# Transposes of an attention tile and the copies of their chunks, three steps behind its scores instead of two

## The chip, the cores and the metric

The kernel runs on one core of one Trainium2 chip. The metric is the device time of one execution in microseconds (us). Each engine of the core (TensorE, VectorE, ScalarE, GpSimd, SyncE for DMA issues) runs its own instructions in the order in which they stand in its program; they wait for each other through semaphores.

## The reference

Two branches of one layer, on x of shape 2 x 1024 x 128, joined by a gated residual:

```python
xn = _layernorm(x, axis=-1)
s = attention(xn, W_Q, W_K, W_V, W_O)          # 16 heads of 64, causal
g = _silu(moe_ffn(xn, gate_w, gate_b, w1, b1, w2, b2))   # 64 experts, top 3, hidden 512
x = x + s * g
```

The attention takes scores[C, c] = k . q for 1024 x 1024 rows of each batch and head, masks what lies above the diagonal, divides by 8, takes the softmax, multiplies with v and sums the heads through W_O. The expert branch routes every token to three of 64 experts, runs each expert on its tokens (matmul, GELU, matmul), and adds the three results with their gates.

## The kernel before

The 16 heads go in 8 pairs. A pair has 32 items: item t is batch `b = t // 16`, row tile `i = (t % 16) // 2` and head `h = t % 2` of the pair. Row tile i has 128 rows and, being causal, i + 1 blocks of 128 columns. So the items of a batch grow from one block to eight, and then the next batch begins again with one.

The work of a pair stands in 32 steps, and each of TensorE, ScalarE and VectorE runs through the same steps. In step s:

- TensorE makes the scores of item s (two f16 matmuls for each run of up to 512 columns, and a mask matmul for the diagonal) into `ps_s[s % 2]`, lines 618 to 621. They wait for the exponential of item s - 2, which frees that buffer.
- VectorE takes the row minimum (line 1047; k carries the factor -1/8, so the minimum is the largest score), and ScalarE the exponential into `probs` (line 787), which has four slots.
- TensorE transposes the blocks of an earlier item into `ps_t` (line 633). Up to four blocks make a chunk. Items of one to four blocks have one chunk, items of five to eight have two. Chunks alternate between two `ps_t` buffers, so a chunk waits for the copy of the chunk two before it.
- The copies to `probsT`: the last chunk of an item by ScalarE (`chunk`, line 806), the first of two by VectorE (`first_chunk`, line 1062). On both engines the copy stands behind the exponential or minimum of the step.
- The rest comes from tables written by hand, one list of uses a step: `rsum` (reciprocal row sums spread out by transposes, line 661), `pv` (probsT times v, line 682), `out` (times W_O, line 690), q, k and v of the next head pair (lines 575 and 579), and the experts: `tok`, `up`, `hidT`, `down` (lines 697, 701, 707, 714). Each use takes one of two `ps_m` buffers in turn. `rsum`, `pv` and `out` exist for each batch and half of its row tiles; those of batch 1, second half, `(1, 1)`, stand at the head of the next pair's steps. `pv` of (1, 1) reads what the transposes of items up to 31 left.

The tables are `FIRST` for pair 0, `SECOND` for pair 1, `MIDDLE` for pairs 2 to 6 (a hardware loop) and for what is left behind the last pair (kind "end"), and `FINAL` for pair 7. Step 2 of ScalarE also holds the GELUs of five expert pairs (line 872), behind the step's copy. In pair 7, step 11, the last `down` ends; from there GpSimd gathers the expert results in 48 indirect transfers (line 551). VectorE sums them a quarter at a time (`gather_sum`, lines 1018 and 1021) and joins them with the attention (`finish`, lines 1035 and 1038); where these stand is in `ENDING`:

```python
ENDING = {("last", 22): [("sum", 0)], ("last", 29): [("sum", 1)],
          ("end", 1): [("sum", 2), ("finish", 0), ("finish", 1)], ("end", 2): [("finish", 2)],
          ("end", 4): [("sum", 3), ("finish", 3)]}
```

Of the kernel before, what the change touches and what calls it, by code (L numbers as in the profile page):

```python
# [63 lines left out]
ITEMS = 2 * B * ROWS  # L64
MID_FFN, LAST_FFN = 5, 2
LAST = PAIRS - 1
SLOTS = 4
SPLIT_STEP = 19
PROLOGUE_USES = 6
PAST_END = 1 << 20  # L70
# [8 lines left out]
def chunk_plan():  # L79
# [9 lines left out]


MIDDLE = {
    1: [("rsum", 1, 1)], 2: [("pv", 1, 1)], 4: [("out", 1, 1), ("hidT", 0)], 5: [("q", 1, 0), ("q", 1, 1)],
    7: [("down", 0), ("hidT", 1)], 8: [("tok", 0)], 9: [("tok", 1), ("down", 1), ("hidT", 2)],
    10: [("hidT", 3)], 11: [("k", 1, 0), ("k", 1, 1)], 12: [("down", 2), ("down", 3)],
    13: [("hidT", 4), ("v", 1, 0)], 14: [("rsum", 0, 0), ("up", 0)], 15: [("pv", 0, 0)],
# [12 lines left out]
}  # L108

SECOND = {  # L110
    1: [("rsum", 1, 1)], 2: [("pv", 1, 1)], 4: [("out", 1, 1)], 5: [("q", 1, 0), ("q", 1, 1)],
    11: [("k", 1, 0), ("k", 1, 1)], 13: [("v", 1, 0)], 14: [("rsum", 0, 0)], 15: [("pv", 0, 0)],
    16: [("out", 0, 0), ("v", 1, 1)], 17: [("rsum", 0, 1)], 18: [("tok", 0)], 19: [("tok", 1), ("up", 0)],
# [55 lines left out]
def build(nc, x, wq, wk, wv, wo, gate_w, gate_b, w1, b1, w2, b2, out):  # L169
# [6 lines left out]
    with ExitStack() as ctx:  # L176
# [35 lines left out]

        probs = sb("probs", [P, SLOTS, S])
        row_min = sb("row_min", [P, 4])
# [14 lines left out]
        hidT = sb("hidT", [P, 2, HB, P])  # L229
# [327 lines left out]
        def _(pe):  # L557
# [45 lines left out]
            def body(p, kind):  # L603
# [20 lines left out]
                def transposes(p, t):  # L624
# [3 lines left out]
                    for c in range(i // GRP + 1):  # L628
# [3 lines left out]
                        for j in range(GRP * c, min(GRP * c + GRP, i + 1)):  # L632
                            last = pe.transpose(ps_t[n % 2][:, P * (j % GRP):P * (j % GRP) + P],  # L633
                                                probs[:, t % SLOTS, P * j:P * j + P], ident[:, :])
                        last.then_inc(t_ready, 1)
# [82 lines left out]
                for s in range(ITEMS):  # L718
                    if kind != "end":
                        scores(s)  # L720
                    if s < 2 and kind != "first":
                        transposes(p - 1, ITEMS - 2 + s)
                    if s >= 2 and kind != "end":
                        transposes(p, s - 2)
                    for use in steps.get(s, ()):
                        misc_use(use).then_inc(misc_ready, 1)

# [4 lines left out]
        def _(act):  # L732
# [42 lines left out]
            def body(p, kind):  # L775
                steps = PLAN[kind][0]

                def exponentials(t):
                    b, i, h = row_tile(t)
                    n = P * (i + 1)  # L780
                    act.wait_ge(min_ready, p * ITEMS + t + 1)
                    if t >= SLOTS:
                        act.wait_ge(t_ready, p * CHUNKS + CHUNK[t - SLOTS, row_tile(t - SLOTS)[1] // GRP] + 1)
# [67 lines left out]
                for s in range(ITEMS):  # L851
                    if kind != "end":
                        exponentials(s)
                    if s < 2 and kind != "first":
                        chunk(p - 1, ITEMS - 2 + s)
                    if s >= 2 and kind != "end":
                        chunk(p, s - 2)
                    if s == 0 and kind != "first":
                        widen(p - 1, 1, 1)
                    if s == GATE_STEP and kind == "first":  # L860
                        act.wait_ge(gate_diff, 1)
                        act.activation(gate[:, :, :], gate[:, :, :], ACT.Exp).then_inc(gate_exp, 1)
                    if s and s % 8 == 0 and kind != "end":
                        widen(p, (s - 8) // 16, (s - 8) // 8 % 2)
                    for e in GELUS.get(kind, {}).get(s, ()):
                        if e < MID_FFN:
                            for i in range(2):
                                act.wait_ge(misc_done[i], uses_before(p, kind, i))
                        else:
                            wait_misc_done(act, p, kind, ("up", e))  # L870
                        x_e = hid[:, e % MID_FFN, :]
                        act.activation(x_e, x_e, ACT.Gelu).then_inc(gelu_done, 1)
                    for use in steps.get(s, ()):
                        consume(use)
                    if s == SPLIT_STEP and kind not in ("last", "end"):

                        wait_misc_ready(act, p, kind, ("v", 1, 1))
                        high_weights(p + 1)
# [9 lines left out]
        def _(dve):  # L888
# [152 lines left out]
            def body(p, kind):  # L1041
# [76 lines left out]
                for s in range(ITEMS):  # L1118
                    if kind != "end":
                        minima(s)  # L1120
                    if s < 2 and kind != "first":
                        first_chunk(p - 1, ITEMS - 2 + s)
                    if s >= 2 and kind != "end":
                        first_chunk(p, s - 2)
                    if s == 0 and kind != "first":
                        reciprocals(p - 1, 1, 1)
                    if s and s % 8 == 0 and kind != "end":
                        reciprocals(p, (s - 8) // 16, (s - 8) // 8 % 2)
                    for use in steps.get(s, ()):
                        consume(use)  # L1130
                    if s == SPLIT_STEP and kind not in ("last", "end"):
                        low_weights(p + 1)
                    for piece in ROUTING.get(s, ()) if kind == "first" else ():
                        route(piece)
                    for what, q in ENDING.get((kind, s), ()):
                        (gather_sum if what == "sum" else finish)(q)
# [28 lines left out]
```

## Time and profile before

| | |
|---|---|
| median of 3 runs | 685.04 us (684.6 to 686.29) |
| the profiled execution | 685.96 us, span 684.1 us |
| TensorE busy | 630.0 us, 92% of the span |
| VectorE busy | 442.8 us, 65% |
| ScalarE busy | 436.3 us, 64% |
| mean granted TensorE clock | 0.982 |

The span runs from the first to the last instruction. Busy shares are means over stages with different limits; matmuls are pipelined and their ends are modelled, so "busy" may hold waiting. The granted clock is a share of 2.4 GHz.

### The profile page before, as it was taken

The page shows a single profiled execution, that of the slowest core. Times are in us where ns is not written, and L with a number is a line of the kernel's source. Part 1 is how long each engine was busy: PE and PEld are TensorE (multiplying, and loading weights), DVE is VectorE, ACT ScalarE, POOL GpSimd, SP SyncE. Part 2 cuts the span into 40 slices and gives each one's busy share as a digit, 9 for nine tenths or more (in the row PEclk, how much of TensorE's full clock was granted, in tenths as well). Part 3 has the DMA queues.
Part 4 walks back from the last instruction along what each step waited for, and adds up shares of the span by engine and source line. Part 5 has one row for each costly group of instructions (what it writes and reads, how often), then busy time and mean ns, then how long its engine had stood idle before and what let it go on. Part 6 is the DMA issues. An engine that isn't in the chain of part 4 may idle for free.

```text
span 684.1 us, 15188 instructions
## 1 busy us (share of the span) xinstructions
PE 630.0 (92%) x4888; PEld 407.2 (60%) x4888; DVE 442.8 (65%) x834; ACT 436.3 (64%) x1032; POOL 100.4 (15%) x113
## 2 busy tenths in 40 slices
PE   4588999799999999999999999999999999998970
PEld 1555565465666666775667656775667656675540
DVE  7689474665747575665846665675846657366773
ACT  3465655664686658775687648865587656876540
POOL 2001777300000000000000000000000000017773
PEclk9989999999999999999999999999999999999995
DMA  3605941231814576057723477056732466226122
GB/s 97 210 2 128 317 104 40 52 105 54 221 39 103 162 194 183 7 138 214 204 80 90 143 190 213 4 142 182 194 123 59 138 195 184 76 74 166 51 63 76
DMA packets 66068, 85.82 MB, mean 125 GB/s; under 512 B 10280, under 2 KB 31164, under 8 KB 66032
## 3 DMA queue, kind: packets, MB, share of 16 engines
q1 hardware_dynamic: 62960, 80.84, 42.4%
q0 software_dynamic: 3072, 4.52, 2.4%
q8 instruction: 20, 0.33, 0.2%
q14 instruction: 16, 0.13, 0.1%
HBM read 53.54 MB, written 8.39 MB: 91 GB/s over the span
## 4 chain that ended last, share of the span: by engine, by line
PE 73%; DVE 9%; POOL 6%; issue 5%; ACT 3%; DMA 1%; SPq 1%; POOLq 0%; DVEq 0%; ACTq 0%
PE ps_m L682 16%; PE ps_t L633 15%; PE ps_s L618 8%; PE ps_s L619 7%; PE ps_m L701 5%; PE ps_m L714 5%; PE ps_m L575 5%; POOL w_sb L551 4%; PE ps_m L690 3%; PE ps_m L707 3%; DVE row_min L1047 3%; PE ps_m L579 2%; POOL b_sb L551 2%; PE ps_m L661 2%; PE ps_s L621 2%
## 5 line engine op out<-in xcount | busy, mean ns | idle before, releaser
L787 ACT ACTIVATE probs<-ps_s,row_min 128x128 f32<-128x128 f32 (+7 forms) x256 | 190.2, 743 | 206.9 <-DVE row_min L1047 203.3
L1047 DVE TENSOR_REDUCE row_min<-ps_s 128x1 f32<-128x128 f32 (+7 forms) x256 | 191.0, 753 | 59.0 <-PE ps_s L621 55.6
L633 PE MATMUL ps_t<-ident,probs 128*128 128x128 f32 x1152 | 177.6, 277 | 10.6 <-DVE probsT L1062 5.9
L633 PEld LDWEIGHTS ps_t<-ident,probs 128*128 128x128 f32 x1152 | 123.7, 141 | 34.8 <-ACT probsT L806 10.2
L618 PE MATMUL ps_s<-q_hl,k_hh 128*128 128x512 f16 (+3 forms) x384 | 126.8, 330 | 13.6 <-ACT probs L787 9.7
L682 PE MATMUL ps_m<-probsT,v_sb 128*64 128x512 f32 (+3 forms) x768 | 130.9, 490 | 0.3 <-ACT probsT L806 0.3
L619 PE MATMUL ps_s<-q_hl,k_ll 128*128 128x512 f16 (+3 forms) x384 | 120.7, 328 | 0.0
L806 ACT ACTIVATE probsT<-ps_t 128x128 f32<-128x128 f32 (+3 forms) x256 | 111.1, 434 | 2.6 <-PE ps_t L633 1.8
L551 POOL DMA_INDIRECT w_sb<-results_dram,from_slot x36 | 36.5, 1014 | 495.0 <-DMA results_dram<-y_sb 484.4
L682 PEld LDWEIGHTS ps_m<-probsT,v_sb 128*64 128x64 f32 x768 | 52.7, 137 | 77.7 <-issue 68.7
L1062 DVE COPY probsT<-ps_t 128x512 f32<-128x512 f32 x128 | 87.3, 682 | 6.2 <-PE ps_t L633 6.2
L922 DVE SCALAR_TENSOR_TENSOR parts<-ps_m,parts 128x512 f16<-128x512 f32 x64 | 42.1, 687 | 57.4 <-ACT parts L754 57.4
L618 PEld LDWEIGHTS ps_s<-q_hl,k_hh 128*128 128x128 f16 x384 | 38.0, 99 | 65.3 <-issue 24.1
L1091 DVE TENSOR_TENSOR z_sb<-ps_m,rec_rows 128x512 f32<-128x512 f32 x32 | 22.0, 688 | 67.5 <-PE ps_m L682 67.4
L621 PE MATMUL ps_s<-mask,ident_b 128*128 128x128 bf16 x256 | 56.3, 220 | 0.0
L542 POOL DMA_INDIRECT slots_dram<-xn,to_slot x48 | 46.9, 977 | 61.8 <-issue 61.8
L575 PE MATMUL ps_m<-xT_hl,w_hl 128*128 128x512 f16 x192 | 52.1, 403 | 1.7 <-DVE parts L922 1.0
L787 ACT ACTIVATION_READ_ACCUMULATOR probs<-ps_s,row_min 128x1 f32 x256 | 50.9, 199 | 0.0
L619 PEld LDWEIGHTS ps_s<-q_hl,k_ll 128*128 128x128 f16 x384 | 37.9, 99 | 20.3 <-issue 0.6
L754 ACT ACTIVATE parts<-ps_m 128x512 f16<-128x512 f32 x64 | 36.2, 603 | 6.1 <-PE ps_m L575 6.0
L690 PE MATMUL ps_m<-w_o,z_sb 128*128 128x128 f32 x256 | 34.3, 278 | 2.7 <-issue 2.7
L690 PEld LDWEIGHTS ps_m<-w_o,z_sb 128*128 128x128 f32 x256 | 30.9, 191 | 7.0 <-DVE tokT L1104 4.1
(94 smaller groups left out, 585.9 us busy)
## 6 DMA issues: line engine op xcount, KB each, us to landing
w_sb<-w_in SPq DMA_DIRECT2D x32, 512.0 KB, 3.6
w_sb<-w_in SPq DMA_DIRECT2D x64, 256.0 KB
q_hl<-parts SPq DMA_DIRECT2D x64, 128.0 KB
k_hh<-parts SPq DMA_DIRECT2D x64, 128.0 KB
k_ll<-parts SPq DMA_DIRECT2D x64, 128.0 KB
b_sb<-b_in SPq DMA_DIRECT2D x64, 128.0 KB, 3.6
slots_dram<-w_sb SPq DMA_DIRECT2D x4, 512.0 KB, 4.1
b_sb<-b_in SPq DMA_DIRECT2D x64, 32.0 KB
```

Of the source, the lines that this page charges most:

```text
L551: pool.indirect_dma_start(gathered[t // GRP][:, t % GRP, k, :], None, results, bass.IndirectOffsetOnAxis(ap=from_slot[:, n:n + 1], axis=0) ...
L575: last = pe.matmul(ps_m[bank][:, :], w, x[:, at:at + W4], start=(m == 0), stop=(m == 2))
L618: pe.matmul(o, k_hh[b][:, h, rows], q_hl[b][:, h, cols], start=True, stop=False)
L619: last = pe.matmul(o, k_ll[b][:, h, rows], q_hl[b][:, h, cols], start=False, stop=not has_diagonal)
L621: last = pe.matmul(ps_s[t % 2][:, P * i:n], ident_b[:, :], mask[:, :], start=False, stop=True)
L633: last = pe.transpose(ps_t[n % 2][:, P * (j % GRP):P * (j % GRP) + P], probs[:, t % SLOTS, P * j:P * j + P], ident[:, :])
L682: last = pe.matmul(o[DH * h:DH * h + DH, off:W4], v_sb[b][:, j, DH * h:DH * h + DH], probsT[g][:, h, j, off:W4], start=(j == 0), stop=(j = ...
L690: last = pe.matmul(o[:, P * i:P * i + P], z_sb[:, g, P * i:P * i + P], w_o[:, :], start=True, stop=True)
L787: act.activation(probs[:, t % SLOTS, 0:n], ps_s[t % 2][:, 0:n], ACT.Exp, bias=row_min[:, t % 4:t % 4 + 1], scale=-1.0, accum_out=row_sum[: ...
L806: act.activation(probsT[g][:, h, GRP * g:i + 1, P * (i % GRP):P * (i % GRP) + P], ps_t[n % 2][:, 0:P * m].rearrange("p (a b) -> p a b", b= ...
L1047: dve.tensor_reduce(row_min[:, t % 4:t % 4 + 1], ps_s[t % 2][:, 0:P * (i + 1)], AX_X, ALU.min).then_inc(min_ready, 1)
L1062: dve.tensor_copy(probsT[1][:, h, 0:GRP, P * (i % GRP):P * (i % GRP) + P], ps_t[n % 2][:, :].rearrange("p (a b) -> p a b", b=P)).then_inc( ...
```

## The change

`LAG = 3` takes the place of the constant 2 on three engines: the transposes of an item, and both kinds of copies, stand three steps behind its scores. At the head of a pair three items of the pair before are left instead of two. `pv` of (1, 1) moves from step 2 to step 3 in the tables `MIDDLE` and `SECOND`; in `FINAL` it stood at step 3 already.

```diff
+LAG = 3
 MIDDLE = {
-    1: [("rsum", 1, 1)], 2: [("pv", 1, 1)], 4: [("out", 1, 1), ("hidT", 0)], 5: [("q", 1, 0), ("q", 1, 1)],
+    1: [("rsum", 1, 1)], 3: [("pv", 1, 1)], 4: [("out", 1, 1), ("hidT", 0)], 5: [("q", 1, 0), ("q", 1, 1)],
 SECOND = {
-    1: [("rsum", 1, 1)], 2: [("pv", 1, 1)], 4: [("out", 1, 1)], 5: [("q", 1, 0), ("q", 1, 1)],
+    1: [("rsum", 1, 1)], 3: [("pv", 1, 1)], 4: [("out", 1, 1)], 5: [("q", 1, 0), ("q", 1, 1)],
...
                 for s in range(ITEMS):
                     if kind != "end":
                         scores(s)
-                    if s < 2 and kind != "first":
-                        transposes(p - 1, ITEMS - 2 + s)
-                    if s >= 2 and kind != "end":
-                        transposes(p, s - 2)
+                    if s < LAG and kind != "first":
+                        transposes(p - 1, ITEMS - LAG + s)
+                    if s >= LAG and kind != "end":
+                        transposes(p, s - LAG)
```

The same four lines change on ScalarE (`exponentials`, `chunk`) and on VectorE (`minima`, `first_chunk`). One line is added at the top, so every line number of the changed kernel is higher by one.

TensorE, loop pairs, from the rsum of step 1 to the pv of (1, 1). Before, T31 (two chunks of four blocks) is ahead of this; behind rsum come the scores of step 2 and the one block of item 0:

```order
L633 MATMUL ps_t1<-ident,probs 128x128 x4
L641 ISA
L659 REGISTER_ALU
L661 MATMUL ps_m1<-ident,rec_wide 128x128 x4
L611 REGISTER_ALU
L618 MATMUL ps_s0<-q_hl0,k_hh0 128x256
L619 MATMUL ps_s0<-q_hl0,k_ll0 128x256
L621 MATMUL ps_s0<-mask,ident_b 128x128
L631 REGISTER_ALU
L633 MATMUL ps_t0<-ident,probs 128x128
L641 REGISTER_ALU
L671 REGISTER_ALU
```

After, from the scores of step 2 on:

```order
L622 MATMUL ps_s0<-mask,ident_b 128x128
L628 REGISTER_ALU
L632 REGISTER_ALU
L634 MATMUL ps_t0<-ident,probs 128x128 x4
L634 MATMUL ps_t1<-ident,probs 128x128 x4
L612 REGISTER_ALU
L619 MATMUL ps_s1<-q_hl0,k_hh0 128x256
L620 MATMUL ps_s1<-q_hl0,k_ll0 128x256
L622 MATMUL ps_s1<-mask,ident_b 128x128
L632 REGISTER_ALU
L634 MATMUL ps_t0<-ident,probs 128x128
L642 REGISTER_ALU
```

The two chunks of item 31 now stand between the scores of steps 2 and 3, and only the scores of step 3 and one block lie between them and the pv, which is next in both.

ScalarE, loop pairs, steps 9 and 10, before: exponential and copy of each step, with the widening of reciprocals or a `hidT` copy.

```order
L787 ACTIVATE probs,row_sum<-ps_s1,row_min 128x640
L804 REGISTER_ALU
L806 ACTIVATE probsT0<-ps_t1 128x4x128
L331 REGISTER_ALU x2
L848 ACTIVATE hidT<-ps_m0 128x512
L781 REGISTER_ALU
L787 ACTIVATE probs,row_sum<-ps_s0,row_min 128x768
L331 REGISTER_ALU
L804 REGISTER_ALU
L806 ACTIVATE probsT1<-ps_t1 128x128
```

After, the steps 10 and 11:

```order
L788 ACTIVATE probs,row_sum<-ps_s0,row_min 128x768
L805 REGISTER_ALU
L807 ACTIVATE probsT0<-ps_t1 128x4x128
L332 REGISTER_ALU x2
L849 ACTIVATE hidT<-ps_m1 128x512
L782 REGISTER_ALU
L788 ACTIVATE probs,row_sum<-ps_s1,row_min 128x768
L332 REGISTER_ALU
L805 REGISTER_ALU
L807 ACTIVATE probsT1<-ps_t1 128x128
```

The four-block copy of item 7 went from behind the exponential of 640 columns to behind the first one of 768.

VectorE at the end of the program, before: both first chunks left over (items 30 and 31), the reciprocals, then the sum of the third quarter (`b1_sb`) and the finishes.

```order
L1062 COPY probsT1<-ps_t0 128x4x128
L1068 RECIPROCAL row_rec<-row_sum 128x8
L1062 COPY probsT1<-ps_t0 128x4x128
L1018 TENSOR_SCALAR xn<-b1_sb,gate 128x128 x4
L1021 SCALAR_TENSOR_TENSOR xn<-b1_sb,gate,xn 128x128 x8
L1035 TENSOR_TENSOR xn<-xn,s_acc 128x512
L1038 TENSOR_TENSOR xn<-xn,parts 128x512
L1035 TENSOR_TENSOR xn<-xn,s_acc 128x512
L1038 TENSOR_TENSOR xn<-xn,parts 128x512
L1091 TENSOR_TENSOR z_sb<-ps_m0,rec_rows 128x512
```

After, from the second of these copies (now that of item 30) on:

```order
L1063 COPY probsT1<-ps_t0 128x4x128
L1019 TENSOR_SCALAR xn<-b1_sb,gate 128x128 x4
L1022 SCALAR_TENSOR_TENSOR xn<-b1_sb,gate,xn 128x128 x8
L1036 TENSOR_TENSOR xn<-xn,s_acc 128x512
L1039 TENSOR_TENSOR xn<-xn,parts 128x512
L1036 TENSOR_TENSOR xn<-xn,s_acc 128x512
L1039 TENSOR_TENSOR xn<-xn,parts 128x512
L1063 COPY probsT1<-ps_t0 128x4x128
L1036 TENSOR_TENSOR xn<-xn,s_acc 128x512
L1039 TENSOR_TENSOR xn<-xn,parts 128x512
L1092 TENSOR_TENSOR z_sb<-ps_m0,rec_rows 128x512
```

The first chunk of item 31 is now copied behind the sum and two finishes, and z comes behind the third finish.

## Rows read from the trace of the kernel before

**Rows 1.** The page: busy time, share of the span and instructions

```profile
PE 630.0 (92%) x4888; PEld 407.2 (60%) x4888; DVE 442.8 (65%) x834; ACT 436.3 (64%) x1032; POOL 100.4 (15%) x113
```

**Rows 2.** Stretches from first scores to first scores: us, PE busy, PEclk, DMA

```profile
104.23:183.21 78.98, 72.70 (x513) 0.98 0.32 83
...
261.50:339.78 78.28, 78.28 (x616) 1.00 0.50 140
...
496.38:574.69 78.31, 78.31 (x617) 1.00 0.50 140
```

**Rows 3.** Chain that ended last, in order of time: start, us, what

```profile
609.20 1.53 DMA results_dram<-y_sb
...
676.09 0.88 DVE xn L1018 x4
```

**Rows 4.** Timeline, turn into pair 4: start, us, engine, line, what

```profile
342.41 0.65 PE L661 MATMUL ps_m<-ident,rec_wide 128*128 128x128 f32 x4
...
342.90 0.27 PE L618 MATMUL ps_s<-q_hl,k_hh 128*128 128x256 f16 x1
...
343.17 0.28 PE L633 MATMUL ps_t<-ident,probs 128*128 128x128 f32 x1
...
343.38 1.08 PE L682 MATMUL ps_m<-probsT,v_sb 128*64 128x512 f32 x4
...
343.83 0.48 ACT L787 ACTIVATE probs<-ps_s,row_min 128x256 f32<-128x256 f32 x1
```

**Rows 5.** Timeline, pair 3, steps 17 and 18: T15, its copies, T16

```profile
303.48 1.04 PE L633 MATMUL ps_t<-ident,probs 128*128 128x128 f32 x8
...
304.12 0.69 DVE L1062 COPY probsT<-ps_t 128x512 f32<-128x512 f32 x1 [0.15 <-PE ps_t L633]
...
304.56 0.60 ACT L806 ACTIVATE probsT<-ps_t 128x512 f32<-128x512 f32 x1
...
305.07 0.28 PE L633 MATMUL ps_t<-ident,probs 128*128 128x128 f32 x1
```

**Rows 6.** Timeline, pair 3, steps 3 and 4: z and the out

```profile
270.84 0.28 PE L618 MATMUL ps_s<-q_hl,k_hh 128*128 128x256 f16 x1
...
270.95 0.69 DVE L1091 TENSOR_TENSOR z_sb<-ps_m,rec_rows 128x512 f32<-128x512 f32 x1 [5.44 <-PE ps_m L682]
...
271.24 0.33 PE L618 MATMUL ps_s<-q_hl,k_hh 128*128 128x384 f16 x1
...
271.84 1.09 PE L690 MATMUL ps_m<-w_o,z_sb 128*128 128x128 f32 x8
...
272.97 0.69 DVE L1100 TENSOR_TENSOR s_acc<-ps_m,s_acc 128x512 f32<-128x512 f32 x1 [0.53 <-PE ps_m L690]
```

**Rows 7.** Timeline, pair 3, steps 10 and 11: exponential, T9, copy of T8

```profile
284.56 0.90 ACT L787 ACTIVATE probs<-ps_s,row_min 128x768 f32<-128x768 f32 x1 [0.52 <-DVE row_min L1047]
...
285.18 0.92 PE L633 MATMUL ps_t<-ident,probs 128*128 128x128 f32 x5
...
285.45 0.27 ACT L806 ACTIVATE probsT<-ps_t 128x128 f32<-128x128 f32 x1
```

**Rows 8.** Timeline, pair 7 and the end: pv, third sum, z

```profile
579.95 5.81 PE L682 MATMUL ps_m<-probsT,v_sb 128*64 128x512 f32 x32
...
660.63 0.91 DVE L1018 TENSOR_SCALAR xn<-b_sb,gate 128x128 f32<-128x128 f32 x4 [2.36 <-DMA b_sb<-results_dram,from_slot]
...
666.47 0.68 DVE L1091 TENSOR_TENSOR z_sb<-ps_m,rec_rows 128x512 f32<-128x512 f32 x1
```

**Rows 9.** Stretches, TensorE alone, columns as in rows 2

```profile
132.00:134.00 2.00, 1.26 (x12) 0.97 0.85 196
134.00:137.00 3.00, 3.00 (x17) 0.50 0.59 137
137.00:138.00 1.00, 1.00 (x10) 0.86 0.94 215
...
670.00:672.00 2.00, 0.00 (x0) 0.50 0.46 114
```

More of the change, by code:

```diff
@@ L853, in body @@
                         exponentials(s)
[L854 to L857, printed above, removed]
+                    if s < LAG and kind != "first":
+                        chunk(p - 1, ITEMS - LAG + s)
+                    if s >= LAG and kind != "end":
+                        chunk(p, s - LAG)
                     if s == 0 and kind != "first":
@@ L1120, in body @@
                         minima(s)
[L1121 to L1124, printed above, removed]
+                    if s < LAG and kind != "first":
+                        first_chunk(p - 1, ITEMS - LAG + s)
+                    if s >= LAG and kind != "end":
+                        first_chunk(p, s - LAG)
                     if s == 0 and kind != "first":
```

## The prediction

> **What bounds the kernel now.** I read the page first. TensorE is busy for 92% of the span and nothing else is above 65% [rows 1]. Then the span cut at the first scores of each pair. The five pairs of the hardware loop take 78.3 us each, and TensorE shows no idle time in them at all; the second pair takes as long with 6 us of idle in it [rows 2]. So up to the last pair the time is set by TensorE's own order of work. Then the chain of waits at the end: from the landing of the last expert result, issued at 609.20, it runs over GpSimd's 48 gathers to the sum of the last quarter, which starts at 676.09 [rows 3]. What TensorE does after 609.2 us is beside the chain, as long as it is done in time. So the change is worth what it does up to step 11 of the last pair, and in addition what it does to the very end.
>
> "Busy" here is modelled: a matmul that waits behind another can hide its wait. I therefore read the timeline and take the distance between starts. Names: T31 are the transposes of item 31, and so on. T has one or two chunks; the first of two goes to VectorE's copy, the last to ScalarE's. A block of T costs 0.11 us (VectorE's copy starts after four blocks, ScalarE's after eight, 0.44 us later [rows 5]).
>
> **What the change does not do.** No instruction is added or removed. TensorE never waited for an exponential ahead of a transpose: scores of step s already wait for the exponential of item s-2. So one more step of slack frees no wait of that kind. What changes is what stands between a transpose, its copy and whoever needs the copy.
>
> **Turn of the pair: T31 in front of the pv of batch 1.** Before, T31 stands in step 1, then rsum (342.41), scores of step 2 (342.90), T0 (343.17), and pv starts at 343.38 without waiting [rows 4]. After, rsum comes at about the same point, since T30 meets the same late copies there that T31 met. Then scores, T31 at T0's place (343.17), scores of step 3, T0, pv. TensorE alone would be at pv after 0.88 (eight blocks) + 0.27 + 0.11 + 0.1 us, at 344.53. But ScalarE's copy of T31's last chunk starts 1.08 us after T31 does [rows 5], and it stands behind the exponential of item 2. That one comes 0.93 us after its scores and takes 0.48 [rows 4]: 343.83 + 0.48 = 344.31. The copy takes 0.60 [rows 5]: 344.9, pv at 344.95. **Wait: 0.42 us**, where there was none. Bounds: 0 if rsum comes late enough, 0.6 if VectorE's copy, queued behind the minimum of item 2, ends last.
>
> **The out of batch 1.** It needs z, which VectorE makes when pv ends: z starts 0.11 us after TensorE goes on to the next scores and takes 0.69 [rows 6]; with 0.06 to wake TensorE the out can start 0.86 us after pv. Before, two steps stood between them (270.84 to 271.84, 1.00 us), and nothing waited. After there is one: 271.24 to 271.84 is 0.60, less a block, 0.49 us. **Wait: 0.37 us.**
>
> **T8 and its second chunk.** T8 is the first with two chunks; the second goes to the bank that ScalarE frees by copying T7. Before, T7 was copied in step 9, whose other work is long. After it is copied in step 10, behind the exponential of 768 columns. Today the copy at that place is short (0.27 us at 285.45) and T9, started at 285.18, already waits for it [rows 7]. The new one is four blocks, 0.60 us, so what follows starts 0.33 us later; and a block less stands ahead. **Added wait: 0.40 us.** GELU's hidT copy behind it moves too, but step 12 holds two down projections, which cover it. Bounds 0.2 to 0.5. At T24 the same pair stands, but rsum and k lie between: I count 0.07.
>
> **T15 alone in step 18.** T16 needs the bank that VectorE frees by copying T15's first chunk. That copy starts 0.64 us after T15 and takes 0.69 [rows 5]: T16 can start 1.39 us after T15. Before, rsum lay between T15 and T16; after there are only T15's own eight blocks and scores, 0.88 + 0.27. **Wait: 0.20 us.** T15 behind T14 has rsum and scores between them and waits for nothing. I add 0.08 for the scores of step 8, which wait for an exponential already and get one block less of cover.
>
> Sum for a pair of the loop: 0.42 + 0.37 + 0.40 + 0.20 + 0.15 = 1.54 us; five pairs, **7.7 us**. From the bounds (pv 0 to 0.6, T8 0.2 to 0.5, the others halved or one and a half times) a pair may cost 0.8 to 2.2.
>
> **The other pairs.** In the first VectorE is the later engine (routing), and one copy fewer in that stretch gives back up to 0.6; T14, T15 and T16 without an rsum between them cost 0.6 and T24 0.1, and the scores of the second pair's step 0 wait for a transfer, which takes back none of it. I take +0.6. The second pair has idle time of its own at T8 and T24, so those terms are nearly covered: +0.8. In the last pair pv already stood at step 3 and long steps surround T8: +0.3. One T of five blocks is not yet done when the last down projection ends: -0.5. Before the gathers start: 7.7 + 0.6 + 0.8 + 0.3 - 0.5 = **8.9 us**.
>
> **The tail.** VectorE's copy of T31's first chunk used to come ahead of the sum of the third quarter; now it stands behind it and two finishes. The sum starts at 660.63 when its gathers land, and VectorE is free at 666.47 [rows 8]. So the copy (0.69 [rows 5]) ends at 667.15 and pv starts at 667.2. pv takes 5.81 [rows 8]: z at 673.1 to 673.8; the out and its sum start 0.06 and 1.13 us later [rows 6]: 675.0 to 675.7. The last sum stands behind it and starts at 676.09 [rows 3]. It fits by 0.4 us if TensorE runs at full clock. But TensorE then has nothing ahead of pv while VectorE is at those sums, from 660.6 to 667.2. The trace shows what follows when it stands: in the second pair, where it waited, the granted clock fell to 0.50 (1.2 GHz) for some 3.4 us (0.97 of 132 to 134, 0.50 to 137, 0.86 in the next microsecond), and after its last out it is 0.50 again at 670 [rows 9]. If pv meets such a stretch at 1.2 GHz, it loses half of it, 1.7 us, and the tail is **1.3 us** longer; with twice that stretch 3.0; at full clock 0. I take 1.3.
>
> The Trainium skill says the same of an idle TensorE ("TensorE: Matmul & The Clock Gate", section "What's actually happening": the throttled state is the default and activity releases it). By that rule pv would start at half clock; without it the tail would add nothing and the sum would be 1.3 us less. The rows above agree with it.
>
> Total: 8.9 + 1.3 = +10.2 us. The profiled execution took 685.96 us (span 684.1), 0.9 above the median of 685.04: 696.2 by the first, **695.3 by the median**.
>
> **Rivals.**
> - *Same work, same time.* TensorE shows no idle time in 391 us of loop and its work is the same, so nothing changes: 685, chance 0.07. Against: the distances between starts show that waits hide in "busy", and T9's is one.
> - *The waits are there but mostly covered:* pv's and T8's copies come at the low bounds, 0.8 a pair, and the clock stays up in the tail: 4 + 1.2 = +5, 690; slower still. Chance 0.15 for 687.1 to 691.
> - *Faster:* eight blocks now stand in steps 2 and 18, which had one. T30 and T31 stood in steps 0 and 1 with tiny scores: 2.63 us from the first scores (339.78 [rows 2]) to rsum [rows 4] for sixteen blocks (1.76) and two scores of under 0.2, so about 0.5 of waiting for copies. If the move took this away and the pv were covered, seven turns would give 3.5: 681.5. It decides where rsum starts: earlier than 2.5 us after the pair's first scores, with a block less done. Against: T29 and T30 then stand in steps 0 and 1, just as close. Chance 0.06.
> - *Much slower:* ScalarE's five GELUs of step 2 come right behind T31's copy. If the copy stood behind them, pv would wait some 5 us in six pairs, +30; the order excludes that. The milder form is that the new waits add up with the low clock outside the tail. Above 701: 0.07.
> - *Forecast:* 691 to 701, chance 0.65.
>
> **How the numbers follow.** 0.3% (2 us) is about what a measurement of this kernel can tell from no change. Slower: 0.65 + 0.15 + 0.07 = 0.87; the same 0.07; faster 0.06. The range takes the forecast with its bounds and most of the covered case: 688 to 701 holds 8 in 10.
>
> **What would show it.** In the loop pairs of the new profile: 79.8 us a pair in place of 78.3; pv starting 5 us or more after the pair's first scores (now 3.6, of which the moved T31 and scores are 1.1) and released by ScalarE's copy; out starting 0.86 us after pv's end; T8's last block starting after a ScalarE copy of four blocks. The last landing of results near 618. In the tail pv starting right behind VectorE's copy, with a granted clock of 0.5. I am wrong if a loop pair takes 78.3 (no wait is exposed) or if the tail's pv is done before the last gathers land with time to spare.

## The result, and the profile after

The changed kernel takes **698.81 us** (median of 4 runs, 697.89 to 700.34) against 685.15 for the kernel before beside it: ratio 1.020, 95% interval 1.0182 to 1.0218, so about 2% slower. The forecast was 695.3, with a range of 688 to 701. The profiled execution took 699.17 us with a span of 697.4, which is 13.3 us more than before (684.1); the forecast had 10.2 more.

Three pairs of the loop in the profile after, by the same view as [rows 2] (stretch, us, then busy time of TensorE, its weight loads, VectorE, ScalarE and GpSimd with instruction counts, PEclk, DMA share, GB/s):

```profile
182.03:262.68 80.65, 79.19 (x616) 51.41 (x614) 50.29 (x85) 54.49 (x130) 0.00 (x0) 1.00 0.49 136
262.68:343.23 80.55, 79.20 (x616) 51.38 (x614) 50.27 (x85) 54.49 (x130) 0.00 (x0) 1.00 0.51 137
...
504.27:584.80 80.53, 79.23 (x616) 51.28 (x614) 50.29 (x85) 54.50 (x130) 0.00 (x0) 1.00 0.50 136
```

A pair takes 80.5 to 80.65 us instead of 78.3, at the same full clock and with the same instructions. Of the 13.3 us these five pairs make 11.3 (182.03 to 584.80 is 402.77, where 183.21 to 574.69 was 391.48). The two first pairs with what lies ahead of them make -1.2, the last pair up to the end of step 11, which holds its last `down`, +1.0 (35.65 instead of 34.66), and what follows that, called the tail here, +2.2 (697.4 - 620.45 = 76.95, before 684.1 - 609.35 = 74.75).

Which instructions wait is told by TensorE's groups over the five loop pairs (line, operation, names, shape, count | busy us, mean ns | idle us before them, with the releasers). Before, every group has 0.0 of idle time:

```profile
L633 PE MATMUL ps_t<-ident,probs 128*128 128x128 f32 x720 | 108.8, 276 | 0.0
L682 PE MATMUL ps_m<-probsT,v_sb 128*64 128x512 f32 (+1 forms) x480 | 81.8, 490 | 0.0
```

After:

```profile
L634 PE MATMUL ps_t<-ident,probs 128*128 128x128 f32 x720 | 109.2, 276 | 3.6 <-ACT probsT L807 2.5
L683 PE MATMUL ps_m<-probsT,v_sb 128*64 128x512 f32 (+1 forms) x480 | 81.8, 490 | 1.4 <-ACT rec_rows L843 0.8 <-ACT probsT L807 0.2
...
L691 PE MATMUL ps_m<-w_o,z_sb 128*128 128x128 f32 x160 | 22.6, 284 | 1.3 <-DVE z_sb L1092 1.3
```

That names the transposes, pv and the out, but all groups together sum to 6.8 us, and the pairs grew by 11.3: the rest hides in "busy". The distances from one step's first scores to the next's show all of it. Means of pairs 3 to 5 in us, worked out from the timeline (the steps that changed by more than one block of T, 0.11, and two that other runs change):

| step | before | after | e6 | e10 | e12 |
|---|---|---|---|---|---|
| 0, 1 | 3.12 | 3.00 | 3.12 | 3.04 | 2.93 |
| 2, 3 | 6.62 | 7.83 | 6.62 | 7.81 | 6.65 |
| 4 | 2.01 | 2.40 | 2.40 | 2.40 | 2.01 |
| 7 | 2.68 | 2.78 | 2.68 | 2.52 | 2.67 |
| 10, 11 | 4.60 | 4.94 | 4.60 | 4.18 | 4.42 |
| 12 | 3.47 | 3.36 | 3.47 | 3.50 | 3.47 |
| 18, 19 | 2.00 | 3.10 | 1.99 | 3.10 | 1.99 |
| 26, 27 | 6.00 | 6.22 | 6.00 | 5.89 | 6.00 |
| pair | 78.29 | 80.53 | 78.68 | 79.35 | 77.94 |

A step length must be cleared of the blocks of T that moved. Step 2 has T31 instead of T0 and step 18 has T15 instead of T16, seven blocks or 0.77 us more each; steps 0, 4, 10, 16 and 26 are among the fourteen that have one less (0.11); steps 7, 11, 19 and 27 have as many as before. That leaves as new waiting 0.44 for pv (steps 2 and 3), 0.50 for the out (step 4), 0.10 in step 7, 0.45 in step 11, 0.09 in step 16, 0.34 in step 19 and 0.34 in step 27.

The wait of pv, timeline of pair 3 after (start, us, engine, line, what, [idle <- releaser]):

```profile
265.95 1.04 PE L634 MATMUL ps_t<-ident,probs 128*128 128x128 f32 x8
267.08 0.59 ACT L807 ACTIVATE probsT<-ps_t 128x512 f32<-128x512 f32 x1
267.34 0.14 PEld L634 LDWEIGHTS ps_t<-ident,probs 128*128 128x128 f32 x1 [0.30 <-DVE probsT L1063]
267.75 0.23 PEld L683 LDWEIGHTS ps_m<-probsT,v_sb 128*64 128x64 f32 x4 [0.28 <-ACT probsT L807]
267.78 5.81 PE L683 MATMUL ps_m<-probsT,v_sb 128*64 128x512 f32 x32
```

T31 starts at 265.95, its last copy at 267.08 (1.13 later) behind the exponential of item 2, and pv follows that copy. It starts 5.10 us after the pair's first scores (262.68); before it was 3.60 [rows 2, 4]. T0, just ahead of pv, is held too: it starts 1.39 us after T31 (267.34), behind VectorE's copy of T31's first chunk, so a faster ScalarE copy alone would give back only part of pv's wait. z and the out of the same pair:

```profile
273.63 0.69 DVE L1092 TENSOR_TENSOR z_sb<-ps_m,rec_rows 128x512 f32<-128x512 f32 x1 [5.90 <-PE ps_m L683]
274.45 1.15 PE L691 MATMUL ps_m<-w_o,z_sb 128*128 128x128 f32 x8 [0.26 <-DVE z_sb L1092]
```

The out starts 0.93 us after the scores that follow pv (273.52), where it started at once before [rows 6], and its eight matmuls take 1.15 instead of 1.09. T8's second chunk, and then T24's with pv of (1, 0) behind it:

```profile
288.01 0.59 ACT L807 ACTIVATE probsT<-ps_t 128x512 f32<-128x512 f32 x1
288.65 0.33 PE L634 MATMUL ps_t<-ident,probs 128*128 128x128 f32 x1 [0.49 <-ACT probsT L807]
...
329.10 0.59 ACT L807 ACTIVATE probsT<-ps_t 128x512 f32<-128x512 f32 x1
329.58 0.60 ACT L843 ACTIVATE rec_rows<-ps_m 128x512 f32<-128x512 f32 x1
330.23 0.20 PEld L683 LDWEIGHTS ps_m<-probsT,v_sb 128*64 128x64 f32 x4 [0.35 <-ACT rec_rows L843]
```

In step 11 the wait is the foreseen one, for the four-block copy of T7. In step 27 it is another: T24 does not wait, but pv takes the `ps_m` buffer that rsum used, and that buffer is read out by ScalarE's `rec_rows`, behind the copy of T23. Before, that copy had one block (0.27 us), and `rec_rows` started 0.16 us after it; now it has four (0.59) and `rec_rows` starts 0.48 after it:

```profile
325.65 0.27 ACT L806 ACTIVATE probsT<-ps_t 128x128 f32<-128x128 f32 x1
325.81 0.60 ACT L842 ACTIVATE rec_rows<-ps_m 128x512 f32<-128x512 f32 x1
```

Steps 18 and 19 after, T15 alone and T16 behind it:

```profile
307.74 1.04 PE L634 MATMUL ps_t<-ident,probs 128*128 128x128 f32 x8
308.38 0.69 DVE L1063 COPY probsT<-ps_t 128x512 f32<-128x512 f32 x1
309.12 0.14 PEld L634 LDWEIGHTS ps_t<-ident,probs 128*128 128x128 f32 x1 [0.30 <-DVE probsT L1063]
309.32 0.30 PE L698 MATMUL ps_m<-ident,tok 128*128 128x128 f32 x1
309.56 0.65 PE L702 MATMUL ps_m<-w_sb,tokT 128*64 128x512 f32 x2
```

T16 starts 1.39 us after T15, as worked out. And a wait costs more than its length: TensorE takes 0.43 us from T16 (309.13) to `up`. Before it did the same in 0.31, of which these rows of before show the last two:

```profile
305.46 0.28 PE L633 MATMUL ps_t<-ident,probs 128*128 128x128 f32 x1
305.57 0.27 PE L697 MATMUL ps_m<-ident,tok 128*128 128x128 f32 x1
305.77 0.65 PE L701 MATMUL ps_m<-w_sb,tokT 128*64 128x512 f32 x2
```

The tail after (T31's first chunk, pv, z, and the last quarter's sum), and TensorE in the stretches around it:

```profile
675.25 0.74 DVE L1036 TENSOR_TENSOR xn<-xn,s_acc 128x512 f32<-128x512 f32 x1 [0.63 <-ACT xn L884]
...
677.97 0.68 DVE L1063 COPY probsT<-ps_t 128x512 f32<-128x512 f32 x1
678.86 7.82 PE L683 MATMUL ps_m<-probsT,v_sb 128*64 128x512 f32 x32 [6.22 <-issue]
686.79 0.69 DVE L1092 TENSOR_TENSOR z_sb<-ps_m,rec_rows 128x512 f32<-128x512 f32 x1 [6.82 <-PE ps_m L683]
689.36 0.86 DVE L1019 TENSOR_SCALAR xn<-w_sb,gate 128x128 f32<-128x128 f32 x4
```

```profile
674.00:676.00 2.00, 0.00 (x0) 1.00 0.25 59
676.00:678.00 2.00, 0.00 (x0) 0.53 0.30 84
678.00:682.00 4.00, 3.14 (x8) 0.50 0.76 214
682.00:684.00 2.00, 2.00 (x10) 0.76 0.31 83
684.00:686.00 2.00, 2.00 (x14) 1.00 0.12 33
```

pv stands behind VectorE's copy and runs its first part at 1.2 GHz (granted clock 0.50): 7.82 us in place of 5.81 [rows 8]. The chain of waits of this profile no longer runs over the gathers; at its end it reads (start, us, what):

```profile
678.86 7.82 PE ps_m L683 x32
686.69 0.90 issue
...
690.26 1.15 DVE xn L1022 x4
```

### The profile page after: what moved, and what is told of

Read it like the earlier page. It is cut to its first block, busy times and chain, and to the rows that moved or that the text cites. A ratio compares the mean times of both kernels' runs of the same rounds, so it can differ in the third digit from the quotient of the medians.

```text
span 697.4 us, 15193 instructions
## 1 busy us (share of the span) xinstructions
PE 636.1 (91%) x4888; PEld 409.8 (59%) x4888; DVE 443.8 (64%) x834; ACT 438.4 (63%) x1032; POOL 100.2 (14%) x113
## 4 chain that ended last, share of the span: by engine, by line
PE 66%; DVE 15%; issue 6%; ACT 6%; SPq 3%; DMA 2%; ACTq 0%; DVEq 0%
PE ps_m L683 17%; PE ps_t L634 12%; PE ps_s L619 7%; PE ps_s L620 6%; DVE row_min L1048 6%; PE ps_m L702 5%; PE ps_m L691 4%; PE ps_m L715 4%; SPq L370 3%; PE ps_m L576 3%; PE ps_m L580 2%; ACT probsT L807 2%; DVE probsT L1063 2%; PE ps_m L708 2%; ACT probs L788 2%
## 5 line engine op out<-in xcount | busy, mean ns | idle before, releaser
L619 PE MATMUL ps_s<-q_hl,k_hh 128*128 128x512 f16 (+3 forms) x384 | 126.7, 330 | 15.5 <-ACT probs L788 10.4
L683 PE MATMUL ps_m<-probsT,v_sb 128*64 128x512 f32 (+3 forms) x768 | 132.9, 495 | 7.8 <-issue 6.2
L683 PEld LDWEIGHTS ps_m<-probsT,v_sb 128*64 128x64 f32 x768 | 55.8, 138 | 84.8 <-issue 73.1
```

The costliest lines, as they stand in the source:

```text
L619: pe.matmul(o, k_hh[b][:, h, rows], q_hl[b][:, h, cols], start=True, stop=False)
L683: last = pe.matmul(o[DH * h:DH * h + DH, off:W4], v_sb[b][:, j, DH * h:DH * h + DH], probsT[g][:, h, j, off:W4], start=(j == 0), stop=(j = ...
```

## The experiments

Two theories stood against each other. *Queue order*: the copies come late because on ScalarE and VectorE they stand behind the exponential, the minimum or the finishes, so a change of that order gives the time back. *Local cover*: each wait only lacks work beside it, so moving some in takes it away, and the gains add up. The rival to both: the cost is the moved pv, not the lag. Each run was timed beside the kernel before (684.89 to 685.67 us), and the ratios are to it. "Changed kernel" is the one of the change.

### e6: only the table's part, without the lag

```diff
# kernel before
-    1: [("rsum", 1, 1)], 2: [("pv", 1, 1)], 4: [("out", 1, 1)
+    1: [("rsum", 1, 1)], 3: [("pv", 1, 1)], 4: [("out", 1, 1)
```

> Kernel before with the table's part alone: lag of two, pv of batch 1 in step 3. Local waits: T31's copy has a step more of cover, so pv waits for nothing as before; the out has only the scores and two blocks of step 4 ahead of it, so it waits about 0.4 us in each loop pair and the second: pair 78.3 -> 78.7, total 685.1 -> 687.5; the tail is unchanged. Rival, the pv's place makes no difference as long as its copies are done: 685.1.

Measured: 687.64 us, ratio 1.0027 (1.0016 to 1.0038), pair 78.68. Step 4 alone grows, 2.01 to 2.40. Row of pair 3:

```profile
273.01 1.15 PE L690 MATMUL ps_m<-w_o,z_sb 128*128 128x128 f32 x8 [0.16 <-DVE z_sb L1091]
```

So the moved pv alone costs 0.39 us a pair, all at the out; the pair of the change is 2.24 longer, so the lag is most of it.

### e5: the lag without the moved pv

```diff
# changed kernel
-    1: [("rsum", 1, 1)], 3: [("pv", 1, 1)], 4: [("out", 1, 1)
+    1: [("rsum", 1, 1)], 2: [("pv", 1, 1)], 4: [("out", 1, 1)
```

> Changed kernel with the table's part undone: lag of three, but the pv of batch 1 in step 2 as before, right behind T31. Local waits: pv now waits for ScalarE's whole copy of T31's last chunk, about 0.85 us instead of 0.47; but the out in step 4 has the scores of steps 3 and 4 ahead of it again and waits for nothing (-0.5). Pair about 80.4, total 698.3 (-0.5). Rival, the table's move costs most of the loss: pair near 79.3 and total near 692.

Measured: 699.69, ratio 1.020 (1.0186 to 1.0216), pair 80.48. Step 4 is back at 2.01, and steps 2 and 3 grow by nearly as much (0.35), since pv, now right behind T31, waits that much longer for the same copy. With the lag, pv's place decides next to nothing: what one wait loses the other gains.

### e1, e2, e3: work moved beside one wait each

```diff
# e1, changed kernel
-    4: [("out", 1, 1), ("hidT", 0)]
+    4: [("hidT", 0), ("out", 1, 1)]
# e2, changed kernel
-    9: [("tok", 1), ("down", 1), ("hidT", 2)], 10: [("hidT", 3)],
+    9: [("tok", 1), ("hidT", 2)], 10: [("down", 1), ("hidT", 3)],
# e3, changed kernel
-    19: [("tok", 2), ("up", 1)], 20: [("down", 4)],
+    18: [("down", 4)], 19: [("tok", 2), ("up", 1)],
```

> Changed kernel with one edit: in step 4 of the loop pairs hidT 0 stands ahead of the out of batch 1. Local waits (my theory): a loop pair loses 0.5 us because TensorE waits in step 4 for VectorE to make z; four blocks of hidT (0.43 us) ahead of the out cover nearly all of it, and nothing else moves: a loop pair 80.5 -> 80.1, step 4 2.40 -> 1.95, in all about -2 us against the changed kernel (697). Rival, the waits are conserved (ScalarE and VectorE set the pace and a covered wait comes back at the next place): pair stays 80.5, total 698.8.

> Changed kernel with one edit: the second down of the loop pairs stands in step 10 instead of step 9, so it lies between T7 and T8, and covers ScalarE's copy of T7. Local waits: step 11 loses its 0.5 us wait of T8's second chunk; steps 9 to 11 7.81 -> 7.3, pair 80.5 -> 80.0, total -2.4 us (696.4). Rival, conserved waits: step 11 gets short, but the exponential of item 9 or the copy behind it is waited for in step 10 or 12, pair stays 80.5.

> Changed kernel with one edit: the fifth down of the loop pairs stands in step 18 instead of step 20, behind T15, so that it lies between T15 and T16. Local waits: step 19 takes 1.61 again instead of 1.95, pair 80.5 -> 80.2, total -1.7 us (697.1); step 20, now with scores and one block only, could take back up to 0.2 a pair if the exponential of item 19 is late. Rival, conserved waits: pair 80.5.

Measured: 699.52 (1.0184 to 1.0238), 699.67 (1.0171 to 1.0230) and 701.54 (1.0209 to 1.0264); pairs 80.37, 80.45 and 80.94. Each wait went where it was covered: step 4 by 0.37, steps 9 to 11 by 0.38, steps 18 to 20 by 0.34. It came back next door: in e1 0.22 in steps 5 and 7, in e2 0.31 in step 12, and in e3 0.22 in step 21 and 0.56 in step 23, where a v projection waits for a buffer that VectorE frees:

```profile
317.71 0.82 PE L576 MATMUL ps_m<-xT_hl,w_hl 128*128 128x512 f16 x3 [0.38 <-DVE parts L923]
```

All uses share two `ps_m` buffers in turn, so a use put elsewhere changes which earlier use its neighbours wait for. Local cover is true of the one wait and false of the sum.

### e8: e2's move in the kernel before

> Kernel before with one edit of its table: the second down of the loop pairs in step 10 instead of step 9. In the kernel before, step 11 holds a wait of about 0.3 us of T9's second chunk for ScalarE's copy of T8. The down lies ahead of it and covers it: pair 78.3 -> 78.0, total -1.5 us (683.6). Rival: T8's second chunk in step 10 now has less ahead of it and waits instead (the long step 9 covered it): pair 78.3 or more.

Measured: 689.71, ratio 1.0056 (1.0044 to 1.0068), pair 79.25. In the kernel before the move opens a wait in step 10, where T8's second chunk now comes too soon for the copy of T7; steps 9 to 12 grow by 0.96:

```profile
283.55 0.33 PE L633 MATMUL ps_t<-ident,probs 128*128 128x128 f32 x1 [0.85 <-ACT probsT L806]
```

### e4: the end in another order

```diff
# changed kernel
-          ("end", 1): [("sum", 2), ("finish", 0), ("finish", 1)], ("end", 2): [("finish", 2)],
+          ("end", 2): [("sum", 2), ("finish", 0), ("finish", 1)], ("end", 3): [("finish", 2)],
```

> Changed kernel with one edit, behind the last pair: the sum of the third quarter and the two finishes stand in step 2 (behind VectorE's copy of T31's first chunk), the third finish in step 3 behind z, which is the order of the kernel before. My theory: the last pv starts near 673 instead of 679 and at full clock (no half clock ahead of it), the end follows the last gathers again: from the last down of step 11 to the end 74.8 us instead of 77.0, total -2.3 us (696.5). Loop pairs unchanged at 80.5. Rival, the tail is bound by the gathers anyway and the late pv is hidden: total unchanged, 698.8.

Measured: 698.18, ratio 1.0196 (1.0167 to 1.0226), span 696.4. The tail's part of it is plain in the profile: VectorE copies T31's chunk ahead of the third sum, pv starts 51.5 us after the end of the last pair's step 11 (673.44 - 621.92) instead of 58.4, and at full clock (1.00 in each 2 us from 670 to 682).

```profile
672.31 0.69 DVE L1063 COPY probsT<-ps_t 128x512 f32<-128x512 f32 x1 [0.81 <-PE ps_t L634]
672.92 0.86 DVE L1019 TENSOR_SCALAR xn<-b_sb,gate 128x128 f32<-128x128 f32 x4
673.44 5.81 PE L683 MATMUL ps_m<-probsT,v_sb 128*64 128x512 f32 x32 [0.73 <-ACT probsT L807]
...
688.33 0.87 DVE L1019 TENSOR_SCALAR xn<-w_sb,gate 128x128 f32<-128x128 f32 x4 [6.32 <-DMA w_sb<-results_dram,from_slot]
```

The last sum waits for its gathers again. From the end of step 11 the tail takes 74.5 us (696.4 - 621.92) instead of 76.95. The medians differ by 0.6 us only, as this execution had been 1.5 us later at the end of step 11, but the tails of all profiles agree with the 2.4 us. In the changed kernel, e1 to e3, e5, e9 and e10, which keep its order at the end, the tail takes 75.9 to 77.0 us and pv 7.15 to 8.59; in e4 and e7, which have the other, 74.5 and 74.6, and pv 5.81 in both; in the five kernels with a lag of two, 74.4 to 75.2. So the order at the end is the cause of the tail's loss. That the total times don't show a gain of this size lies ahead of the tail and stays open.

### e7: all four together

> The four edits together (hidT ahead of out, a down in step 10, a down in step 18, the tail's order) on the changed kernel. Local waits: they add up, 0.43 + 0.5 + 0.3 a loop pair: 80.5 -> 79.3, and 2.3 in the tail: total 698.8 -> 690.3. Left are pv's own wait (0.47), pv at T24 (0.34) and small ones, so it stays above the kernel before. Rival, conserved waits: the edits overlap, total above 694.

Measured: 699.45, ratio 1.0207 (1.0192 to 1.0222), pair 80.73. A clear miss (690.3 was expected), and the end of local cover: the three moves together make the pair 0.2 longer than none, not 1.2 shorter. Only the tail keeps its gain: 74.6 us from the end of step 11 (697.7 - 623.08).

### e9: rsum one step earlier

```diff
# changed kernel
-    25: [("tok", 3), ("up", 2), ("out", 0, 1)],
-    26: [("rsum", 1, 0), ("k", 0, 1)],
+    25: [("tok", 3), ("up", 2), ("out", 0, 1), ("rsum", 1, 0)],
+    26: [("k", 0, 1)],
```

> Changed kernel with one edit of its loop table: the rsum of step 26 stands at the end of step 25. The changed kernel's step 27 takes 3.99 us instead of 3.66, and its pv starts right behind ScalarE's copy of rsum's result (the pv takes the same ps_m buffer), which stands behind the longer copy of T23. If that is the cause, rsum's copy comes a step earlier, step 27 goes to 3.66 or a little above (T24's second chunk may wait 0.1 to 0.3 for T23's copy, which has an rsum less ahead of it), and the pair to 80.2 or 80.5. Rival (the pv waits for T24 or its copies, not for the buffer): step 27 stays at 3.99.

Measured: 701.89, ratio 1.0248 (1.0231 to 1.0264), pair 80.82: slower by 0.29. The wait for `rec_rows` is gone, since it is copied at 328.57, long before pv (332.15). But rsum no longer stands between T23 and T24, and T24's second chunk meets T23's late copy, as T8's does:

```profile
331.17 0.59 ACT L807 ACTIVATE probsT<-ps_t 128x512 f32<-128x512 f32 x1
331.81 0.33 PE L634 MATMUL ps_t<-ident,probs 128*128 128x128 f32 x1 [0.32 <-ACT probsT L807]
```

So the one four-block copy behind a 768-column exponential holds whatever comes next: T24 if nothing covers it, pv through `rec_rows` if rsum does.

### e10: the lag, with ScalarE's copy ahead of its exponential

```diff
# changed kernel, ScalarE's steps
-                    if kind != "end":
-                        exponentials(s)
                     if s < LAG and kind != "first":
                         chunk(p - 1, ITEMS - LAG + s)
                     if s >= LAG and kind != "end":
                         chunk(p, s - LAG)
+                    if kind != "end":
+                        exponentials(s)
```

> Changed kernel, and on ScalarE alone the copy of a step stands ahead of the step's exponential. If the waits of the changed kernel come from copies queued behind an exponential, they go: step 11 3.31 -> 2.9 and step 27 3.99 -> 3.7; pv's wait in step 3 stays (the copy cannot start before T31 is done, 1.08 us behind its start) and so do step 4 (z) and step 19 (VectorE's copy). Pair 80.5 -> 79.7, total 695. Rival: the exponential now waits for the transposes and their copy, the scores two steps on wait for it, and the pair stays at 80.5 or gets longer, most in steps 1 to 3 and 17 to 19, where the scores are small and the copies large.

Measured: 690.95, ratio 1.0083 (1.0068 to 1.0099), pair 79.35. Nothing was covered or moved on TensorE, and a pair is 1.18 us shorter. Step 11 falls from 3.31 to 2.55, step 27 from 3.99 to 3.66 and step 7 from 2.78 to 2.52. Not all of that is what the lag had cost: steps 11 and 7 are now below the 2.86 and 2.68 of the kernel before, so waits that it already had went too. Of the lag's 2.24 us, the parts in these three steps are 0.89 (0.45, 0.34 and 0.10). T8 now goes through without a break:

```profile
288.93 0.71 PE L634 MATMUL ps_t<-ident,probs 128*128 128x128 f32 x5
289.48 1.46 PE L576 MATMUL ps_m<-xT_hl,w_hl 128*128 128x512 f16 x6
```

The waits for VectorE stay: step 4 (z) 2.40, step 19 (T15's first chunk) 1.95. So does the wait of pv: here nothing stands ahead of T31's last copy, which waits for T31's blocks themselves:

```profile
268.71 0.60 ACT L807 ACTIVATE probsT<-ps_t 128x512 f32<-128x512 f32 x1 [0.27 <-PE ps_t L634]
```

ScalarE's queue order is the cause of the parts in steps 7, 11 and 27, and not of those in steps 2 to 4 and 19. The other order on VectorE was not run, but there it has nothing to give at T15: its copy starts 0.64 us after T15 with the lag (308.38 - 307.74) and before, where it stood idle until TensorE was done with the chunk [rows 5].

### e11 and e12: the same order in the kernel before

```diff
# e12, kernel before (e11: the copy first in every step)
+                    copy_first = 6 <= s < 16 or s >= 20
-                    if kind != "end":
+                    if kind != "end" and not copy_first:
                         exponentials(s)
...
                         chunk(p, s - 2)
+                    if kind != "end" and copy_first:
+                        exponentials(s)
```

> Kernel before, and on ScalarE alone the copy of a step stands ahead of the step's exponential. The waits of the kernel before for copies queued behind exponentials (0.25 in step 0, 0.3 in step 11) go: pair 78.3 -> 77.8, total 682.5, better than both kernels. Rival as for the same edit at a lag of three: the exponentials get late instead, pair 78.3 or longer.

> Kernel before, with ScalarE's copy ahead of the exponential in steps 6 to 15 and 20 to 31 alone, where the exponentials are long and the transposes done before their minimum. In the run with the copy first in every step, steps 7 and 11 got 0.28 us shorter, step 0 0.2, and steps 1, 4, 5 and 18 together 1.2 longer, while the first two pairs took 4 us less (half of it the clock). If both signs belong to their steps, this one keeps the gain: pair 78.3 -> 78.0, the first two pairs 1 to 2 us shorter, total 682 to 683.5, faster than both kernels. Rival: the gain in steps 7 and 11 was owed to the waits elsewhere (less haste), pair 78.3, total 685.

Measured: e11 685.48, ratio 1.0006 (0.9997 to 1.0015), pair 79.01; expected was a gain. Steps 11 and 0 gain 0.18 and 0.21, but steps 1, 4 and 18 grow by 0.35, 0.40 and 0.37. Steps are short there, and scores now wait for exponentials that stand behind copies (five loop pairs of e11; before, this group had 0.0):

```profile
L618 PE MATMUL ps_s<-q_hl,k_hh 128*128 128x512 f16 (+2 forms) x240 | 78.9, 329 | 2.2 <-ACT probs L787 2.2
```

e12 leaves those steps as they were: **679.81 us (678.96 to 680.86), ratio 0.9926 (0.9913 to 0.9940)**, faster than both kernels. Its loop pairs take 77.9 us, 0.37 less; the last of them:

```profile
490.78:568.69 77.91, 77.73 (x617) 50.88 (x614) 50.16 (x85) 55.96 (x130) 0.00 (x0) 1.00 0.50 140
```

Step 11 gives 0.18 of that. T9 in step 11 of pair 3:

```profile
280.54 0.76 PE L633 MATMUL ps_t<-ident,probs 128*128 128x128 f32 x5
```

T9's five blocks are modelled as 0.92 us in [rows 7] and take 0.76 here: the wait that the kernel before already had, and that the prediction named, is gone. Step 0 gives 0.21, the larger part. There T30's second chunk waited for ScalarE's copy of T29, which stood behind the exponential of item 31, 1024 columns wide; in the kernel before, pair 3:

```profile
262.26 0.42 PEld L633 LDWEIGHTS ps_t<-ident,probs 128*128 128x128 f32 x4 [0.23 <-ACT probsT L806]
```

The loop gives 1.9 of the 5.3 us. In the profiled executions pair 0 is 1.3 shorter and pair 1 3.0 shorter. Of pair 1's, 1.66 lies in steps 13 to 15, where only the kernel before had a stretch at the low clock [rows 9], and 0.65 and 0.69 in steps 10 and 26, where T8's and T24's second chunks had waited for ScalarE's four-block copies. The first of them in the kernel before:

```profile
125.88 0.33 PE L633 MATMUL ps_t<-ident,probs 128*128 128x128 f32 x1 [0.94 <-ACT probsT L806]
```

In pair 1 the lag takes these two waits out of steps 10 and 26 as well (they are 0.65 and 0.69 shorter, the block that left them not counted), but it sets others up in steps 11 and 27 (+0.76 and +0.34). The copy first in these steps together with a lag of three was not run.

## Why the prediction was right, and where it was wrong

- **Direction and bound: right.** Up to the last pair the time is TensorE's order of work, and every microsecond of waiting in it counts. "Same work, same time" fell: the work is the same and the loop 11.3 us longer.
- **pv at the turn: right in kind and size.** 0.42 was forecast, 0.44 measured, behind the ScalarE copy that was named. The copy started 1.13 us after T31, where 1.14 was worked out (343.17 to 344.31). The exponential ahead of it costs little of that: with the copy first (e10) it starts 1.08 after T31.
- **The out: 0.37 forecast, 0.50 measured.** The wait is right, e6 shows 0.39 for it alone; missing is 0.07 by which it starts later than 0.86, and its own matmuls, 0.06 slower after a wait. T8: 0.40 forecast, 0.45 measured. T15 and T16: 0.20 forecast (its own numbers give 1.39 - 1.15 = 0.24), 0.34 measured, though T16's start was right to the hundredth. The common miss is the restart: I took a wait to cost its length, and behind it TensorE ran up to 0.12 us slower than in an unbroken run (0.43 instead of 0.31 us from T16 to `up`). In the unbroken run T16's weight load starts 0.06 us ahead of its matmul, behind the wait 0.01 (309.12, 309.13); that this is the reason is not tested. At pv the miss is 0.02 only.
- **T24: the failed step.** "At T24 the same pair stands, but rsum and k lie between: I count 0.07." Rsum and k do cover T24. But rsum's own result waits behind the same copy, and pv needs rsum's buffer: 0.34. I had asked who waits for the copy, not who waits for what is queued behind it. e9 and e10 bear it out from both sides.
- **Sum of a pair: 1.54 forecast, 2.24 measured**, just above the 2.2 of the bounds. (Their low end, worked out again from the bounds given, is 0.56 and not 0.8.) 0.27 of the miss is T24, 0.09 a wait in step 16 that the sum did not have, and the rest is spread over the others; the restarts are my reading of it. Times five it is 3.5 us (11.3 measured, 7.7 forecast), more than the whole difference between 10.2 and 13.3.
- **First pairs: +1.4 was forecast, +0.8 of it in pair 1, which was too low for pair 1.** Pair 1 took 78.95 after and 78.98 before [rows 2], but before's holds a stretch at half clock [rows 9], worth 1.7 us, in steps 13 to 15, and after's has a mean clock of 1.00. Outside those three steps pair 1 is 1.46 us longer with the lag (0.11 of it one block of T more), and the same to 0.02 in the five profiles that have these first pairs at a mean clock of 1.00 (after, e1 to e3, e9). Steps 13 to 15 themselves vary from 10.4 to 11.4 us among the five, and take 10.7 with a lag of two at full clock (e11, e12). The new waits are those of the loop (0.43 for pv, 0.50 at the out); that T8 and T24 are nearly covered was right: steps 10 and 11 together stay as they were, and steps 26 and 27 are 0.46 shorter. Pair 0 took 0.4 less, with the seven blocks of T29 (0.77) gone to pair 1; it holds low-clock stretches in all profiles and stays open.
- **Last pair up to the end of step 11:** +1.0 measured, -0.2 forecast (+0.3 - 0.5). 0.22 of it is T29's seven blocks less T9's five, and pair 0, which lacks T29, is shorter by those seven. The waits are 0.43 at pv and 0.27 at T8, where 0.3 was forecast for all: a pv that already stood at step 3 still got T31 a step later, one step ahead of it.
- **The tail: right in kind, 1.3 forecast, 2.2 measured.** pv starts at half clock after TensorE stood still, and the last sum stands behind the out. The clock took 2.0 us (7.82 - 5.81) and not 1.7, and pv came 0.6 later, mostly because a finish waited 0.63 for ScalarE's silu, which the sum left out. TensorE did nothing from 674 to 678, and the granted clock fell to 0.53 in the second half of that; in e4, where it had the transposes and pv close together, it stayed at 1.00. The Trainium skill ("TensorE: Matmul & The Clock Gate", section "What's actually happening") states that the throttled state is the default and that activity releases it; these rows agree with it.
- **The rivals:** "mostly covered" (690) and "faster" did not occur. Rsum came 2.50 us after the first scores, where it came 2.63 before [rows 2, 4] with one block (0.11) more ahead of it, so the move took no wait away there.

In the profile the total is off by 3.1 us (10.2 to 13.3) and the loop alone by 3.6; the last pair and the tail add 2.1 to the miss. What brings the total back are the first two pairs with what lies ahead of them, -1.2 instead of +1.4: 0.8 of it is an earlier start of the first scores, 1.7 the low-clock stretch that only the kernel before had in its profile. That is luck, not forecast.

## What to carry to other kernels

When an operation is moved later in an in-order program, look on each other engine at what its consumer is now queued behind, and then once more at who waits for the result queued behind that one; with two buffers taken in turn a copy reaches an operation that has nothing to do with it. Moving other work beside such a wait did not pay in any of five runs here (e1, e2, e3, e8, e9), since the wait came back a few steps on. Where the late copy stood behind work that could wait, it paid to change the queue of that engine, here by making the copy ahead of the exponential in those steps in which the exponential isn't urgent (e12). Where the copy waits for the transposes themselves, as at pv and T15, no run here gave the time back. In a stretch of TensorE that ran without a wait, expect a new one to cost up to 0.15 us more than its length.

## What the runs showed of the hardware that was not expected

- Matmuls behind a wait start slower than the same ones in an unbroken run: `tok` 0.19 us after T16's start instead of 0.11, `up` 0.24 after that instead of 0.20, the out's eight matmuls 1.15 us instead of 1.09.
- "Busy" of a group can hold a wait of its own: T9's five blocks 0.92 us with it [rows 7], 0.76 without (e12).
- The low-clock stretches in the first two pairs come and go between executions of kernels whose first two pairs are the same: the mean granted clock of pair 1 is 1.00 in the changed kernel, e1, e2, e3 and e9, and 0.98 in e4 and e7, and pair 2 starts anywhere from 182.0 to 183.8 us in these seven. A difference of 1 us in these pairs between two single profiles says nothing.
